# Start and end of a fused graph layer: loads over two queues, identity products ahead of the first x block, ScalarE on the last two output groups

## What was changed

Three things are done. The first loads are dealt out anew over the queues of SyncE and ScalarE: the first x block goes first on ScalarE's queue; the weights are counted on two semaphores, and the product of the first bias and the transposition of the LSTM biases move ahead of the second x block's product. TensorE multiplies the identity by itself four times ahead of the transposition of adj and four times behind it. At the end ScalarE also normalizes the four graphs of the last group but one, which GpSimd did, and issues the last graph's store, which SyncE did.

```diff
--- before.py
+++ after.py
@@ -78,7 +78,8 @@
         forgets += PAIRS[p] * 2 * (p - 1)
     ALL_STEPS = total
     PAIR_GROUPS = 2 * TILE_GRAPHS[SKIPS] // GB
-    WEIGHT_LOADS = 7
+    FIRST_LOADS, OTHER_LOADS = 4, 3
+    WARM_UP = 4
 
 
 
@@ -200,6 +201,7 @@
         carrier = sem("carrier")
         adj_in = sem("adj_in")
         weights_in = sem("weights_in")
+        other_weights_in = sem("other_weights_in")
         first_lstm_in = sem("first_lstm_in")
         lstm_in = sem("lstm_in")
         consts_made = sem("consts_made")
@@ -269,6 +271,7 @@
         last_out = sem("last_out")
         last_three_out = sem("last_three_out")
         last_stored = sem("last_stored")
+        last_but_one_out = sem("last_but_one_out")
         stored = [counter(f"stored_{n}") for n in "012"]
 
 
@@ -427,10 +430,10 @@
                 sp.dma_start(by_graph(x_tile[:, g.ring(2)]),
                              x[bass.ds(g.times(GB), GB)].rearrange("b t d -> t b d")).then_inc(x_in[g.ring(2)], 16)
 
-            sp.dma_start(by_graph(x_tile[:, 0]), x[0:GB].rearrange("b t d -> t b d")).then_inc(x_in[0], 16)
+            sp.dma_start(w0[:], Wg0).then_inc(weights_in, 16)
             sp.dma_start(by_graph(x_tile[:, 1]), x[GB:2 * GB].rearrange("b t d -> t b d")).then_inc(x_in[1], 16)
-            sp.dma_start(w0[:], Wg0).then_inc(weights_in, 16)
-            sp.dma_start(b0_rows[:], bg0.rearrange("(o d) -> o d", o=1).broadcast_to([128, D])).then_inc(weights_in, 16)
+            sp.dma_start(w1[:], Wg1).then_inc(other_weights_in, 16)
+            sp.dma_start(b1_rows[:], bg1.rearrange("(o d) -> o d", o=1).broadcast_to([128, D])).then_inc(other_weights_in, 16)
             load_x(Turn(2))
             sp.dma_start(w_nat[:, 0:BANK].rearrange("k (g d) -> k g d", d=D),
                          Wih[0].rearrange("(g k) d -> k g d", g=4)).then_inc(first_lstm_in, 16)
@@ -451,15 +454,16 @@
                 g = turn - 6
                 if g >= 0:
                     if g < NG - 1:
-                        sp.wait_ge(out_made, seen(g + 1))
+                        if g < NG - 2:
+                            sp.wait_ge(out_made, seen(g + 1))
+                        else:
+                            sp.wait_ge(last_but_one_out, 1)
                         sp.dma_start(out[g * GB:(g + 1) * GB].rearrange("b t d -> t b d"),
                                      by_graph(out_tile[:, g % 3])).then_inc(stored[g % 3], 16)
                     else:
                         sp.wait_ge(last_three_out, 1)
                         sp.dma_start(out[g * GB:B - 1].rearrange("b t d -> t b d"),
                                      by_graph(out_tile[:, g % 3])[:, 0:GB - 1]).then_inc(last_stored, 16)
-                        sp.wait_ge(last_out, 1)
-                        sp.dma_start(out[B - 1], out_tile[:, g % 3, of(GB - 1)]).then_inc(last_stored, 16)
             for n in range(3):
                 sp.wait_ge(stored[n], seen(16 * len(range(n, NG - 1, 3))))
             sp.wait_ge(last_stored, 32)
@@ -561,13 +565,14 @@
                     alone(pool)
                     normalize(0, g, x1[:, g % 4], resid[:, g % 2], range(GB)).then_inc(x1_made, 1)
                 for g in group_at(n, 22):
-                    if g < NG - 1:
+                    if g < NG - 2:
                         pool.wait_ge(shift_made[1], seen(g + 1))
                         pool.wait_ge(stored[g % 3], seen(16 * (g // 3)))
                         alone(pool)
                         normalize(1, g, out_tile[:, g % 3], y[:, g % 3], range(2))
-                for g in [g for g in group_at(n, 23) if g == NG - 2] + [g for g in group_at(n, 24) if g < NG - 2]:
-                    normalize(1, g, out_tile[:, g % 3], y[:, g % 3], range(2, GB)).then_inc(out_made, 1)
+                for g in group_at(n, 24):
+                    if g < NG - 2:
+                        normalize(1, g, out_tile[:, g % 3], y[:, g % 3], range(2, GB)).then_inc(out_made, 1)
                 for g in group_at(n, 0):
                     if g == 0:
                         pool.wait_ge(state_lo_made, seen(STEPS_BEFORE[SKIPS] + 2 * SKIPS))
@@ -585,11 +590,11 @@
 
         @block.scalar
         def _(act):
-            act.dma_start(w1[:], Wg1).then_inc(weights_in, 16)
-            act.dma_start(b1_rows[:], bg1.rearrange("(o d) -> o d", o=1).broadcast_to([128, D])).then_inc(weights_in, 16)
+            act.dma_start(by_graph(x_tile[:, 0]), x[0:GB].rearrange("b t d -> t b d")).then_inc(x_in[0], 16)
+            act.dma_start(b0_rows[:], bg0.rearrange("(o d) -> o d", o=1).broadcast_to([128, D])).then_inc(weights_in, 16)
             act.dma_start(b_in[:, 0], bih.rearrange("p (g k) -> (p g) k", g=4)).then_inc(weights_in, 16)
             act.dma_start(b_in[:, 1], bhh.rearrange("p (g k) -> (p g) k", g=4)).then_inc(weights_in, 16)
-            act.dma_start(wqkv[:], Wqkv).then_inc(weights_in, 16)
+            act.dma_start(wqkv[:], Wqkv).then_inc(other_weights_in, 16)
 
             def activate(s, pair, gate):
                 act.wait_ge(gate_made[gate], seen(s.forgets if gate == GATE_F else s.done))
@@ -703,12 +708,22 @@
             lstm_phase(act, lstm_step, attention_slot, ACT_SLOTS_AFTER)
             for n in range(HEAD, SLOTS):
                 attention_slot(n)
+
+            def finish(g, graphs):
+
+                for b in graphs:
+                    last = nc.scalar.activation(out_tile[:, g % 3, of(b)], y[:, g % 3, of(b)], ACT.Identity,
+                                                bias=shift[:, 1, g % 2, b:b + 1], scale=rstd[:, 1, g % 2, b:b + 1])
+                return last
+
+            act.wait_ge(shift_made[1], seen(NG - 1))
+            act.wait_ge(stored[(NG - 2) % 3], seen(16 * ((NG - 2) // 3)))
+            finish(NG - 2, range(GB)).then_inc(last_but_one_out, 1)
             act.wait_ge(shift_made[1], seen(NG))
             act.wait_ge(stored[(NG - 1) % 3], seen(16 * ((NG - 1) // 3)))
-            for b in range(GB - 1):
-                last = nc.scalar.activation(out_tile[:, (NG - 1) % 3, of(b)], y[:, (NG - 1) % 3, of(b)], ACT.Identity,
-                                            bias=shift[:, 1, (NG - 1) % 2, b:b + 1], scale=rstd[:, 1, (NG - 1) % 2, b:b + 1])
-            last.then_inc(last_three_out, 1)
+            finish(NG - 1, range(GB - 1)).then_inc(last_three_out, 1)
+            act.wait_ge(last_out, 1)
+            act.dma_start(out[B - 1], out_tile[:, (NG - 1) % 3, of(GB - 1)]).then_inc(last_stored, 16)
 
         @block.vector
         def _(dve):
@@ -721,7 +736,7 @@
 
             dve.wait_ge(adj_in, 16)
             nc.vector.tensor_scalar(mask[:], adj_nat[:], 0.0, MASKED, ALU.is_equal, ALU.mult).then_inc(mask_made, 1)
-            dve.wait_ge(weights_in, 16 * WEIGHT_LOADS)
+            dve.wait_ge(weights_in, 16 * FIRST_LOADS)
             nc.vector.tensor_tensor(b_sum[:], b_in[:, 0], b_in[:, 1], ALU.add).then_inc(bsum_made, 1)
             dve.wait_ge(setup_mm, 2)
             nc.vector.tensor_copy(b0_term[:], bank[:, 5, 0:T]).then_inc(setup_out, 1)
@@ -732,6 +747,7 @@
             nc.vector.tensor_scalar(to_gate[:, :, GATE_I:GATE_G], by_gate[:, :, GATE_I:GATE_G], 0.5, None, ALU.mult)
             nc.vector.tensor_copy(to_gate[:, :, GATE_G], by_gate[:, :, GATE_G])
             nc.vector.tensor_scalar(to_gate[:, :, GATE_O], by_gate[:, :, GATE_O], 0.5, None, ALU.mult).then_inc(setup_out, 1)
+            dve.wait_ge(other_weights_in, 16 * OTHER_LOADS)
             nc.vector.tensor_copy(wqk_hi[:], wqkv[:, 0:2 * D]).then_inc(wqk_hi_made, 1)
             dve.wait_ge(mask_made, 1)
             dve.wait_ge(setup_out, 2)
@@ -903,9 +919,16 @@
 
         @block.tensor
         def _(pe):
+            def warm_up():
+
+                for _ in range(WARM_UP):
+                    nc.tensor.matmul(bank[:, 7, 0:T], ident[:], ident[:], start=True, stop=True)
+
             pe.wait_ge(consts_made, 2)
+            warm_up()
             pe.wait_ge(adj_in, 16)
             nc.tensor.transpose(bank[:, 4, 0:T], adj_nat[:], ident[:]).then_inc(setup_mm, 1)
+            warm_up()
 
             def per_graph(out_bank, stationary, moving, made):
                 for b in range(GB):
@@ -1011,6 +1034,11 @@
                 last.then_inc(wt_made, 1)
 
             for g in graph_turns(pe):
+                if g.number == 1:
+                    pe.wait_ge(weights_in, 16 * FIRST_LOADS)
+                    nc.tensor.matmul(bank[:, 5, 0:T], b0_rows[:], adj_t[:], start=True, stop=True).then_inc(setup_mm, 1)
+                    pe.wait_ge(bsum_made, 1)
+                    nc.tensor.transpose(bank[:, 6, 0:SKIPS * 4], b_sum[:], ident[0:SKIPS * 4, 0:SKIPS * 4]).then_inc(setup_mm, 1)
                 if exists(g):
                     if g.number == 0:
                         pe.wait_ge(setup_out, 1)
@@ -1018,11 +1046,8 @@
 
                     pe.wait_ge(ax_out, seen(g.times(1, 0)))
                     per_graph(AX, x_tile[:, g.ring(2)], adj_t[:], ax_made)
-                if g.number == 1:
```

(6 more changed lines are left out.)

## What the kernel has to compute

```python
h = relu(adj @ (x @ Wg0 + bg0))              # for each of the 64 graphs
h = relu(adj @ (h @ Wg1 + bg1))
for p in 1, 2, 3, 4:                         # 128 // p windows of p nodes in each graph
    h[:, last node of each window] = lstm_last(Wih[p-1], Whh[p-1], bih[p-1], bhh[p-1], windows of h)
x = layernorm(x + h)
q, k, v = split(x @ W)                       # four heads of 32
attn = softmax(q @ k.T / sqrt(32) + (0 where adj != 0, -inf where adj == 0))
out = layernorm(x + attn @ v)
```

## Baseline

| | before |
|---|---|
| time, median of 3 runs | 512.0 us (511.57 to 512.8) |
| the profiled execution: its time, its span | 512.03 us, 510.3 us |
| TensorE busy | 484.2 us (95%) |
| VectorE busy | 393.9 us (77%) |
| ScalarE busy | 369.1 us (72%) |
| GpSimd busy | 291.6 us (57%) |

### Its profile

The page is one execution under the profiler, slowest core; times in us unless marked ns, Lnnn a source line. Parts: engine busy times, 40 slices in busy tenths (PEclk is TensorE's granted clock), DMA queues, the critical chain, the costliest instruction groups (busy, mean ns, idle before and its releaser), DMA issues. The chain is left out here.

```text
span 510.3 us, 10173 instructions
## 1 busy us (share of the span) xinstructions
PE 484.2 (95%) x3268; PEld 414.9 (81%) x3268; DVE 393.9 (77%) x914; ACT 369.1 (72%) x783; POOL 291.6 (57%) x390
## 2 busy tenths in 40 slices
PE   5999999889999899999999999789999999999994
PEld 4888888768777798998878777569988999989883
DVE  1478887876787878777776788588888998889884
ACT  1577877676657666666745645399999999999993
POOL 1246656662433323323223255756999999999866
PEclk9999999999999999999999999899999999999998
DMA  5611110000000000000000000001111122111102
GB/s 148 184 41 51 55 41 1 1 22 1 0 0 1 1 1 1 1 0 2 1 0 2 0 22 21 0 22 44 43 43 43 44 63 64 42 43 44 42 23 62
DMA packets 29972, 15.60 MB, mean 31 GB/s; under 512 B 960, under 2 KB 29920, under 8 KB 29920
## 3 DMA queue, kind: packets, MB, share of 16 engines
q1 hardware_dynamic: 29424, 14.62, 9.7%
q10 hardware_dynamic: 496, 0.34, 0.3%
HBM read 10.76 MB, written 4.19 MB: 29 GB/s over the span
## 5 line engine op out<-in xcount | busy, mean ns | idle before, releaser
L597 ACT ACTIVATE late<-bank,gate_bias 128x512 f32<-128x512 f32 (+1 forms) x252 | 143.4, 637 | 28.1 <-PE bank L982 25.2
L484 POOL TENSOR_TENSOR seq_lo<-late,seq_hi 128x512 fp32r<-128x512 f32 (+1 forms) x36 | 46.6, 1295 | 95.7 <-DVE seq_hi L767 94.7
L917 PE MATMUL bank<-seq_hi,wih_hi 128*128 128x512 f32 (+1 forms) x252 | 95.7, 380 | 1.6 <-ACT late L597 1.1
L922 PE MATMUL bank<-seq_lo,wih_hi 128*128 128x512 f32 (+1 forms) x252 | 93.7, 372 | 2.4 <-POOL seq_lo L503 2.4
L918 PE MATMUL bank<-seq_hi,wih_lo 128*128 128x512 f32 (+1 forms) x252 | 93.3, 370 | 0.0
L603 ACT ACTIVATE late<-late 128x512 f32<-128x512 f32 (+1 forms) x72 | 42.0, 583 | 71.0 <-DVE late L753 46.3
L484 POOL TENSOR_TENSOR state_lo<-late,state_hi 128x512 fp32r<-128x512 f32 (+1 forms) x36 | 43.9, 1219 | 72.2 <-DVE state_hi L767 72.2
L660 ACT ACTIVATE late<-late,neg_max 128x128 f32<-128x128 f32 x256 | 81.6, 395 | 2.1 <-DVE neg_max L873 0.8
L762 DVE SCALAR_TENSOR_TENSOR late<-late 128x512 f32<-128x512 f32 (+1 forms) x72 | 53.9, 748 | 31.6 <-ACT late L603 21.0
L749 DVE SCALAR_TENSOR_TENSOR late<-late 128x512 f32<-128x512 f32 (+1 forms) x72 | 69.6, 967 | 8.7 <-ACT late L597 8.6
L1115 PEld LDWEIGHTS bank<-early,late 128*128 128x128 f32 x512 | 63.3, 192 | 1.7 <-issue 0.2
(11 more groups left out here) (95 smaller groups left out, 985.3 us busy)
## 6 DMA issues: line engine op xcount, KB each, us to landing
early<-in_x SPq DMA_DIRECT2D x32, 256.0 KB, 2.7
out_x<-late SPq DMA_DIRECT2D x15, 256.0 KB, 2.2
early<-in_L_gnn_Wih SPq DMA_DIRECT2D x1, 768.0 KB, 4.9
early<-in_L_gnn_Whh SPq DMA_DIRECT2D x1, 768.0 KB, 7.1
early<-in_L_gnn_Wih SPq DMA_DIRECT2D x1, 256.0 KB, 3.1
wqkv<-in_L_gnn_W ACTq DMA_DIRECT2D x1, 192.0 KB, 4.5
out_x<-late SPq DMA_DIRECT2D x1, 192.0 KB, 2.0
w<-in_L_gnn_Wg ACTq DMA_DIRECT2D x1, 64.0 KB, 2.4
```

Of the source, the lines that this page charges most:

```text
L484: nc.gpsimd.tensor_tensor(lo, shaped(state[:, s.stream], s.p), hi.bitcast(F32), ALU.subtract).then_inc(state_lo_made, 1)
L597: nc.scalar.activation(gates[:, s.stream, gate, 0:COLS[s.p]], bank[:, gates_at(s, pair) + gate, 0:COLS[s.p]], ACT.Tanh, bias=gate_bias[:, ...
L917: nc.tensor.matmul(dst, hi, x_hi, start=start, stop=False)
L922: return nc.tensor.matmul(dst, hi, x_lo, start=False, stop=stop)
```

## Forecast, written ahead of the run

The prediction took the change to act at both ends of the span, where TensorE isn't the limit. It counted 2.1 us at the start and 0.9 us at the end, together 3.0: 509.0 us, between 507.7 and 510.6 8 times in 10.

## Measured

New time over old: 0.9957, so close to no change.

The changed kernel takes 510.16 us, the median of 7 runs (508.79 to 510.91), against 512.61 us for the kernel before in its 7 runs (511.57 to 513.65). The ratio is 0.9957, 95% interval 0.9939 to 0.9974: 2.2 us less, between 1.3 and 3.1. One execution of the kernel before, timed beside the first four experiments, took 942.34 us and is left out of all ratios.

What follows compares the result with a forecast made beforehand.

Steps and rivals of the forecast that it cites:

- A shift of the start passes through the middle: Between the two ends nothing is touched, so a shift of the start should pass through to the end.
- The start, counted as 2.1 us: From the first x block's product to the first product with Wg0: the savings together, counted as 2.1 us.
- The term for the loads: At the start: the second to fourth blocks' loads, behind 1.8 MB of LSTM weights, can't follow wholly; no size given.
- The identity products bring the full rate forward and save up to 1.0 us in each of two blocks and 0.5 us behind them: At the start: eight products in TensorE's waiting time save up to 1.0 us per block, 0.5 at the first Wg0 product.
- The bias product in the wait for the first eviction: Behind the second block: bias product and transposition, some 0.6 us, go into the wait for the first eviction.
- GpSimd freed of four normalizations, 0.6 us: At the end: without normalizing the last group but one, GpSimd lets the last inverse deviation move up by 0.6 us.
- Two queues for the last two stores, 0.3 us: At the end: on two queues instead of one behind the other on SyncE, the last store saves another 0.3 us.
- The slower end, 512.9 us: Both ends: no earlier rate, first block held back 0.5 us, bias work waiting, store landing hiding the gain; slower: chance 0.03.

Runs made afterwards that it cites:

- first four experiments: The end's change alone in the kernel before, 511.48 us; the changed kernel without identity products, 509.51, with fifth block's load ahead, 507.58, with last store on SyncE, 509.11.

## Afterwards

### Why the prediction was right in its time and wrong in three of its steps

The measured outcome: 2.2 us less by the ratio (1.3 to 3.1), a median of 510.16 us against a forecast of 509.0 between 507.7 and 510.6. **The main cause of it is that the first x block's load goes first on ScalarE's queue instead of second on SyncE's, so the first stage starts sooner; and the gain stops at 1.2 us there because the fifth block's load stands behind 1.5 MB of LSTM weights.** The load is issued at 0.80 us instead of 1.23 and lands 3.3 us after its issue instead of 4.2. With the new loads but without the identity products the first block's product began at 4.19 us instead of 5.48, the second's ended at 9.18 instead of 10.35, and the first product of the window LSTM (the LSTM over windows of one node) came at 21.50 instead of 22.84, 0.15 us sooner than in the changed kernel. This one load was not moved apart from the other loads and the bias work; but before, the first product waited 1.86 us for it, and in that run it waited for the transposed adj instead. The end adds 0.7 us.

- **A shift of the start passes through the middle.** Right within about 0.4 us. The lead of 1.19 us at the window LSTM's first product (21.65 against 22.84) is 1.17 us at the first step of the end (500.28 against 501.45). That they agree so closely is luck: the stretch between these two points took 478.2 to 478.6 us in seven of the eight profiled executions of the two kernels and their variants. In the eighth, with the fifth block's load moved ahead, it took 479.4 us, and 1.0 us of a lead of 1.9 us was lost to a longer stretch at the lower clock near 322 us.
- **The start, counted as 2.1 us: measured 1.2.** The term for the loads was mis-sized. The savings that the prediction named come to 2.7 us (1.0 for each of two blocks, 0.5 and 0.6, less 0.4); it counted 2.1, which leaves 0.6 us for blocks' loads that "can't follow wholly" behind the LSTM weights, and it gives no source for that share. The trace shows 2.6 us of lead at the fourth block's product (13.21 against 15.77), a wait of TensorE for the fifth block, and 1.2 us of lead behind it: 1.4 us lost instead of 0.6. The prediction also had the wrong blocks there, the second to the fourth: the second's load goes out at 1.71 us without a wait, the third's and fourth's at 7.17 and 9.07 us as products end, and only the fifth's is behind both large weight loads. It is issued at 12.01 us, and the weight loads ahead of it stand behind the end of the second block's product, which moved by only 1.3 us (9.04 against 10.35). That the load's place is the limit was shown by moving it: with the fifth block issued ahead of the recurrent weights TensorE didn't wait and the window LSTM began at 19.94 us instead of 21.65. The kernel then took 507.58 us, ratio 0.9925 (0.9897 to 0.9952) against 0.9957 (0.9939 to 0.9974); the intervals overlap, so the times alone don't show this gain.
- **The identity products bring the full rate forward and save up to 1.0 us in each of two blocks and 0.5 us behind them.** Right on the rate for the second block, wrong in their worth. The second block's product took 1.13 us instead of 2.05 and the first product with Wg0 1.02 instead of 1.53, but the first block's still took 1.73. And the first block had landed by 4.1 us (issued at 0.80, 3.3 us to landing), while the products kept it waiting until 5.40: without them the second block's product ended at 9.18 us against 9.04, and the kernel took 509.51 us, no more than with them. Put alone into the kernel before they moved the window LSTM by 0.6 us, and the time, 511.4 us, can't be told from no change (ratio 0.9987, 0.9966 to 1.0008). With the fifth block's load moved ahead, so that its wait was gone, they were worth 0.23 us at the window LSTM (19.94 against 20.17) in the one pair of traces. The prediction saw that they might end 0.4 us behind the block's old arrival; it didn't set them against its new one.
- **The bias product in the wait for the first eviction.** As said: in the changed kernel it and the transposition lie between 6.97 and 7.53 us, ahead of the end of that eviction at 7.77. What it saved behind the second block falls into the waits for the later blocks. It wasn't tried by itself.
- **GpSimd freed of four normalizations, 0.6 us.** Right, measured 0.7: from its first step for the last group but one to the last normalization 5.19 us instead of 5.91. The wait of GpSimd's next step that the prediction meant gave 0.55 us of it. The other 0.17 us it had not named: VectorE's residual sum of the last graph took 0.45 us while GpSimd normalized, as it did with the identity products alone, and 0.29 us in the changed kernel, where GpSimd stood idle. With the lines of the end alone in the kernel before, the stretch from that step to the end of the span was 8.17 us, against 8.85 before and 8.12 after.
- **Two queues for the last two stores, 0.3 us.** Wrong: nothing. With the store back on SyncE the end behind the last normalization's start took 2.96 us, with two queues 2.93. The small store goes out 0.37 us sooner and lands 0.4 us slower beside the larger one. The Trainium skill, page "DMA: Bandwidth & Descriptors", section "Issuing engines are not separate DMA queues", says that transfers from all engines run on the same 16 DMA engines and interleave, so that a second issuer saves only the time of issuing. The traces agree: 0.37 us of issue time was saved, and with the landing of the small store at 2.1 us instead of 1.7 nothing was left of it.
- **The slower end, 512.9 us.** It didn't come, and its 0.9 us above the kernel before were not added up. Of its conditions two held in part: the identity products held the first block back, and the last store's longer landing took away the gain of its earlier issue. The other two didn't: the rate rose earlier, and the bias product ran without a wait for its loads.

The sum by the traces is 1.2 + 0.7 = 1.9 us, which is the whole difference of the two spans; 3.0 us were counted. The medians differ by 2.45 us. Less 1.9 us alone the kernel before's 512.61 us would have come to 510.7 us, just outside the range, so it is in part luck within the spread of the runs that the time lies inside it; its terms were further off than the time.

### What to carry to other kernels

When a start is to be shortened, follow the new arrival times through the queue until the lead settles, and see what each later load stands behind: a lead of 2.6 us shrank to 1.2 us at one block that was issued behind weights which nobody needed yet. Work put in to raise TensorE's rate is paid for as soon as the data it fills the wait for arrives earlier; two measures that each shorten the same wait don't add. Ahead of counting a store's earlier issue as a gain, look at how long it takes to land beside its neighbour.

### What the runs showed of the hardware that was not expected

- At the start the products take twice as long, as between the clock's two levels of 1.2 and 2.4 GHz, while the granted clock reads 1.00 throughout; only the durations show it. With the identity products from 1.41 us on, the second block's product was near the full rate, at which such a product takes 1.05 us, in three kernels (1.13 us at 7.91, at 8.24 and at 7.64 us).
- Without them the rise came at different times with the same code ahead of it: the third block's product, begun at 12.3 to 12.5 us, took 1.05 us in one execution and 1.92 us in another, and without the identity products the second block's took 2.08 and 1.87 us. The Trainium skill, page "TensorE: Matmul & The Clock Gate", section "What's actually happening", calls the point of the rise variable from run to run; these rows agree.
- In each of the eight profiled executions TensorE waits 3.0 to 3.1 us for GpSimd once, at about 320 us, and the granted clock then falls to its lower level. In one execution it stayed there about twice as long as in the others: it read 0.80, 0.50 and 0.85 in the three stretches of 4 us from 318 us, against 1.00, 0.78 and 0.79 in the changed kernel, and that execution lost 1.0 us of its lead over the changed kernel there. In another variant whose TensorE had been busy for as little of the first of these stretches (0.90 us, against 0.88) it read 1.00, 0.59 and 0.98, and nothing was lost.
